# A GRU solved by repeated passes over chunks of the sequence: its seven early steps on a bfloat16 copy of W_hh, and a new order of the work around them

## The diff under test

Steps 3 to 9 multiply with an unscaled bfloat16 copy of W_hh and with a bfloat16 state. GpSimd copies three quarters of it, one behind each blind step, and VectorE the last quarter. The scale of W_hh, its float16 high half and the low half are made later, during steps 3 to 10 (the split into the low half moves from steps 3 to 10 to steps 5 to 10); the sums of magnitudes of the last quarter move from ScalarE to VectorE. GpSimd rounds the gates of x to bfloat16 for each of the steps 3 to 9, and scales the candidate's part of x one step at a time in steps 6 to 15. Three steps' x products run together in place of five, two more and step 5's in two halves around step 3's gates come before the loop, and those of steps 6 to 9 go into steps 3 to 7. Four small loads move from ScalarE's queue to the front of SyncE's, and `carry` behind W_hh. The magnitudes of w1 start at step 6, three pieces a step, in place of step 4, two a step.

```diff
...
@@ -105,8 +105,9 @@
     RING = 3
-    AHEAD = 8
-    TOGETHER = 5
+    AHEAD = 6
+    TOGETHER = 3
+    ROUGH = 6
     G3 = 3 * P
...
@@ -151,6 +152,7 @@
         by_c = sb("by_c", [P, P], F32)
+        by_h = sb("by_h", [P, P], BF16)
         carry_h = sb("carry_h", [P, P], F32)
@@ -182,6 +184,9 @@
         x_again = late[:, 0:KC * T].rearrange("p (k n) -> p k n", k=KC)
+        whh_rough = late[:, :].bitcast(BF16).rearrange("p (k j n) -> p k j n", k=KC, j=KC)
+        rough_gates = base[:, :, :].rearrange("p i n -> p (i n)")[:, 0:ROUGH * G3 // 2].bitcast(BF16)\
+            .rearrange("p (i n) -> p i n", i=ROUGH)
         w12t = stage[:, 0:KC * H].bitcast(BF16).rearrange("p (j k n) -> p j k n", j=2, k=KC)
...
@@ -296,33 +307,27 @@
-        X_JOBS = [(BLIND + i, 1) for i in range(2 * (STEPS - AHEAD))]
         X_MATMULS = KC * KC
+        X_JOBS = {BLIND: [(6, 0), (6, 1)], BLIND + 1: [(7, 0)], BLIND + 2: [(7, 1), (8, 0)],
+                  BLIND + 3: [(8, 1), (9, 0)], BLIND + 4: [(9, 1)]}
         def x_home(i):
-            return bank[i] if i < AHEAD - 1 else x_bank[0] if i == AHEAD - 1 else x_bank[1 + i % 2]
+            return bank[{7: 5, 8: 6, 9: 5}.get(i, i)]
         def x_before(i):
-            return i - 1 if i > AHEAD - 1 else (5 if i == AHEAD - 1 else 0)
-        def x_part(t, late_part):
-            if (t, late_part) in X_JOBS:
-                n = X_JOBS.index((t, late_part))
-                return AHEAD + n // 2, n % 2
-            return None
-        def x_ready(t):
-            return [AHEAD + n // 2 for n in range(1, len(X_JOBS), 2) if X_JOBS[n][0] == t - 1]
-        READY = (4, 20, 34)
+            return {7: 6, 8: 7, 9: 8}.get(i, 0)
+        def to_take(t):
+            return [t + 1] if TOGETHER + 2 <= t + 1 < STEPS and t > BLIND else []
+        READY = (6, 20, 34)
         MEAN = (12, 26, 40)
         AT_ONCE = 2
-        SPLIT_AT = (3, 3, 4, 4, 5, 5, 6, 6, 7, 8, 9, 10)
+        SPLIT_AT = (5, 6, 6, 7, 7, 8, 8, 9, 9, 10, 10, 10)
         LOG = MEAN[-1] + 1
@@ -333,7 +338,7 @@
             if i == 0:
-                return [m for m in (2 * since, 2 * since + 1) if 0 <= since < PIECES // 2]
+                return [m for m in range(3 * since, 3 * since + 3) if 0 <= m < PIECES]
             return [m for m in (3 * since, 3 * since + 1) if m < PIECES]
@@ -368,6 +373,10 @@
         def _(sp):
+            sp.dma_start(identf[:, :], ident).then_inc(small_in, 16)
+            sp.dma_start(b_in, b_rows).then_inc(small_in, 16)
+            sp.dma_start(b_to_in, b_to).then_inc(small_in, 16)
+            sp.dma_start(h_given[:, :, :], h0_t).then_inc(small_in, 16)
             sp.dma_start(xT[:, :, :], x_t.rearrange("(k p) n -> p k n", p=P)).then_inc(x_in, 16)
@@ -376,6 +385,7 @@
                 sp.dma_start(whh_raw[:, k, j, :], rows[k, :, j, :]).then_inc(whh_in[n], 16)
+            sp.dma_start(carry_h[:, :], carry).then_inc(carry_in, 16)
             for i, w in enumerate((w1, w2, w3)):
@@ -412,17 +422,30 @@
             last.then_inc(const_done, 1)
-            pool.wait_ge(small_in, 80)
+            pool.wait_ge(small_in, 64)
             pool.tensor_copy(identb[:, :], identf[:, :]).then_inc(const_done, 1)
             pool.wait_ge(bias_sb, 1)
             pool.tensor_copy(gates[:, :, quarter(0)], bias[:, quarter(0)].unsqueeze(1).broadcast_to([P, STEPS, P]))\
                 .then_inc(hn_sb, 1)
-            def scale_x(first, places):
-                pool.wait_ge(x_sb, first + len(places))
-                pool.tensor_scalar(gates[:, places[0]:places[-1] + 1, quarter(XN)],
-                                   gates[:, places[0]:places[-1] + 1, quarter(XN)], C, None, ALU.mult)\
+            def round_roughly(k):
+                pool.wait_ge(whh_in[k], 16)
+                pool.tensor_copy(whh_rough[:, k, :, :], whh_raw[:, k, :, :]).then_inc(rough_by_pool, 1)
+            def round_gates(t):
+                pool.wait_ge(x_sb, t + 1)
+                pool.wait_ge(hn_sb, 1)
+                at_least(pool, first_ps, main_count.inputs(t) - ROUGH)
+                pool.tensor_copy(rough_gates[:, (t - BLIND) % ROUGH, :], gates[:, place(t), 0:G3])\
+                    .then_inc(rough_gates_done, 1)
+            def scale_x(s):
+                pool.wait_ge(inner_done, s + 1)
+                pool.wait_ge(scales_done, 1)
+                pool.tensor_scalar(gates[:, s, quarter(XN)], gates[:, s, quarter(XN)], C, None, ALU.mult)\
                     .then_inc(xn_scaled, 1)
@@ -535,6 +558,8 @@
                 s = place(t)
+                if BLIND < t + 1 < BASE:
+                    round_gates(t + 1)
                 if t and s == 0:
@@ -545,12 +570,14 @@
                     less_base(t, place(t + 1) == 0, place(t + 1), main_count.stored(t + 1 - STEPS))
+                if t + 1 == BLIND:
+                    round_roughly(t)
+                    round_gates(BLIND)
                 whole_state(t, BLIND <= t + 1 < LAST)
-                if t == BLIND - 1:
-                    pool.wait_ge(scales_done, 3)
-                    scale_x(0, [place(i) for i in range(AHEAD)])
-                for i in x_ready(t):
-                    scale_x(i, [place(i)])
+                if t < BLIND - 1:
+                    round_roughly(t)
+                if BASE - 4 <= t < BASE - 4 + STEPS:
+                    scale_x(t - BASE + 4)
                 if BASE <= t + 1 < LAST:
@@ -622,10 +649,14 @@
+                if c is main_count and t < BASE:
+                    pe.wait_ge(rough_gates_done, main_count.inputs(t))
+                    pe.matmul(all_sums(t)[:, HN:UPDATE, :], by_h[:, :], rough_gates[:, (t - BLIND) % ROUGH, 0:2 * P],
+                              start=True, stop=False, skip_group_check=True)
+                    pe.matmul(sums(t, UPDATE), by_h[:, :], rough_gates[:, (t - BLIND) % ROUGH, 2 * P:],
+                              start=True, stop=False, skip_group_check=True)
+                    return
                 if c is main_count:
-                    if t < STEPS:
-                        pe.wait_ge(x_sb, t + 1)
                     at_least(pe, gates_kept, c.stored(min(t - 4, LAST - 1)))
@@ -654,6 +685,8 @@
+                if t == BASE:
+                    pe.wait_ge(carry_in, 16)
                 pe.wait_ge(old_done, t)
...
@@ -734,29 +770,32 @@
                         to_row(rowm[:, KC + 1:KC + 2], max_done, 1)
-                    if k == 1 and i == TOGETHER - 1:
-                        everywhere(P, 1)
                 if k == 0:
-                    pe.wait_ge(small_in, 80)
+                    pe.wait_ge(small_in, 64)
                     pe.matmul(shift_bank[:, :], b_to_in, b_in, start=True, stop=True, skip_group_check=True)\
                         .then_inc(bias_ps, 1)
+                if k == 1:
+                    everywhere(P, 1)
             x_matmuls(TOGETHER, None)
-            x_matmuls(TOGETHER + 1, 0)
-            to_row(rowm[:, KC:KC + 1], max_done, 2)
-            x_matmuls(TOGETHER + 1, 1)
-            everywhere(P + 1, 2)
-            for i in range(TOGETHER + 2, AHEAD):
-                x_matmuls(i, None)
-            pe.wait_ge(scales_done, 3)
-            pe.wait_ge(hn_sb, 1)
-            for t in range(BLIND - 1, MAIN):
+            x_matmuls(TOGETHER + 1, None)
+            pe.wait_ge(by_h_done, 1)
+            x_matmuls(TOGETHER + 2, 0)
+            put_gates(BLIND, main_count)
+            x_matmuls(TOGETHER + 2, 1)
+            for t in range(BLIND, MAIN):
                 s, mode = place(t), kind(t)
                 if t == BLIND:
-                    pe.wait_ge(whh_hi_done, KC + 1)
-                if mode != "blind":
-                    pe.wait_ge(change_done, main_count.inputs(t))
-                    first_products(t, change_hi[:, t % RING, :], whh_hi).then_inc(first_ps, 1)
-                    update_products(t, change_hi[:, t % RING, :], whh_hi).then_inc(update_ps, 1)
+                    pe.wait_ge(rough_by_pool, BLIND)
+                    pe.wait_ge(rough_by_dve, 2)
+                if t == BASE:
+                    pe.wait_ge(hi_by_act, 2)
+                    pe.wait_ge(hi_by_dve, 2)
+                pe.wait_ge(change_done, main_count.inputs(t))
+                state, w = (rough_change(t), whh_rough) if mode == "coarse" else (change_hi[:, t % RING, :], whh_hi)
+                first_products(t, state, w).then_inc(first_ps, 1)
+                update_products(t, state, w).then_inc(update_ps, 1)
+                if t == BLIND:
+                    to_row(rowm[:, KC:KC + 1], max_done, 2)
                 if t in MEAN:
@@ -767,14 +806,16 @@
                     update_products(t - 1, change_hi[:, (t - 1) % RING, :], whh_lo).then_inc(rest_ps, 1)
-                if (job := x_part(t, 0)) is not None:
+                for n, job in enumerate(X_JOBS.get(t, [])):
                     x_matmuls(*job)
+                    if t == BLIND and n == 0:
+                        everywhere(P + 1, 2)
+                if t + 1 == BASE:
```

(152 more changed lines are left out.)

## What the kernel has to compute

```python
def cell(h, x):                        # one step of the GRU, T = 512 tokens, 4 sequences, D = 512
    gi = x @ W_ih + b_ih
    gh = h @ W_hh + b_hh
    i_r, i_z, i_n = jnp.split(gi, 3, axis=-1)
    h_r, h_z, h_n = jnp.split(gh, 3, axis=-1)
    r = jax.nn.sigmoid(i_r + h_r)
    z = jax.nn.sigmoid(i_z + h_z)
    n = jnp.tanh(i_n + r * h_n)
    h_new = (1.0 - z) * n + z * h
    return (h_new, h_new)
...
def _linear_bit(x, w, g):              # H = 2048 hidden columns
    xq = _act_quant(_rmsnorm(x, g))    # rounded to 8 bits by the token's largest value
    wq = _ternary_quant(w)             # round(tanh(w / mean|w|)) * arctanh(mean|w|)
    return jnp.einsum('bsd,od->bso', xq, wq)
swish = jax.nn.silu(_linear_bit(y, w1, g1))      # y: the states of the GRU
x_v = _linear_bit(y, w2, g2)
out = x + _linear_bit(swish * x_v, w3, g3)
```

## The kernel as it stood

| what | value |
|---|---|
| median of 3 runs | 247.76 us (246.99 to 247.9) |
| the profiled execution's own time | 248.53 us |
| its span, slowest core (all cores 242.2 to 246.7) | 246.7 us |
| granted TensorE clock of the cores | 0.903 to 0.947 |
| TensorE matmul busy | 174.2 us (71%) |
| VectorE busy | 166.8 us (68%) |
| ScalarE busy | 145.2 us (59%) |
| GpSimd busy | 104.0 us (42%) |

### Its profile

How to read it: one execution, slowest core, us unless ns; L and a number is a source line. 1 busy time by engine, 2 the same in 40 slices (tenths; PEclk the granted TensorE clock), 3 DMA queues, 4 the chain that set the end, 5 groups by cost and what they waited for, 6 DMA issues and landing times.

```text
span 246.7 us, 7979 instructions; the slowest of 8 cores (242.2 to 246.7 us)
## 1 busy us (share of the span) xinstructions
PE 174.2 (71%) x3214; PEld 116.2 (47%) x3214; DVE 166.8 (68%) x476; ACT 145.2 (59%) x384; POOL 104.0 (42%) x224
## 2 busy tenths in 40 slices
PE   0299987696578887677877767874727716886890
PEld 0134434354457666566766656663525413343350
DVE  0013485878767887987788888567656765789831
ACT  2005554457686887876567797538565643678710
POOL 0001224344344434555555555338882902485200
PEclk9999999799999999999999999799785575999598
DMA  6999999800000466510054555000000000000011
GB/s 187 267 337 339 267 255 260 199 20 0 3 4 3 130 185 172 150 59 3 3 149 126 179 154 174 3 3 18 14 17 13 16 8 11 0 0 5 0 43 50
DMA packets 9223, 23.59 MB, mean 96 GB/s; under 512 B 1100, under 2 KB 3028, under 8 KB 9052
## 3 DMA queue, kind: packets, MB, share of 16 engines
q1 hardware_dynamic: 8716, 22.68, 31.6%
q10 hardware_dynamic: 464, 0.35, 0.5%
HBM read 21.98 MB, written 0.52 MB: 91 GB/s over the span
## 4 chain that ended last, share of the span: by engine, by line
DVE 25%; POOL 22%; PE 22%; issue 15%; ACT 7%; DMA 5%; SPq 1%; POOLq 1%; DVEq 0%; ACTq 0%
PE banks L609 7%; PE banks L651 6%; POOL room_a L442 5%; POOL share_old L432 5%; DVE change_flat L1060 5%; POOL states L452 4%; DMA stage<-w_ih 4%; PE banks L704 4%; DVE change_hi L1064 3%; DVE share_new L1045 2%; DVE late L1185 2%; ACT reset L846 2%; DVE inner L1037 2%; PE banks L634 2%; POOL at L488 1%
## 5 line engine op out<-in xcount | busy, mean ns | idle before, releaser
L651 PE MATMUL banks<-whh_hi,change_hi 128*32 128x256 f16 x752 | 31.3, 288 | 41.4 <-DVE change_hi L1064 40.3
L651 PEld LDWEIGHTS banks<-whh_hi,change_hi 128*32 128x32 f16 x752 | 16.6, 99 | 54.2 <-DVE change_hi L1064 51.1
L609 PE MATMUL banks<-stage 128*32 128x384 f32 x320 | 32.0, 541 | 10.7 <-DMA stage<-w_ih 10.7
L432 POOL TENSOR_TENSOR share_old<-update,states 128x128 f32<-128x128 f32 x45 | 21.1, 468 | 40.4 <-ACT update L848 38.1
L452 POOL TENSOR_TENSOR states<-share_new,share_old 128x128 f32<-128x128 f32 x50 | 22.7, 455 | 35.9 <-DVE change_flat L1060 33.1
L846 ACT ACTIVATE reset<-banks 128x128 f32<-128x128 f32 x47 | 13.0, 276 | 42.0 <-PE banks L651 42.0
L963 ACT ACTIVATE raw<-raw,at 128x512 f32<-128x512 f32 x48 | 31.7, 710 | 0.0
L634 PE MATMUL banks<-gates,identf 128*128 128x256 f32 x60 | 23.6, 478 | 0.0
L956 ACT ACTIVATE scr<-raw 128x512 f32<-128x512 f32 x38 | 23.3, 617 | 0.0
L609 PEld LDWEIGHTS banks<-stage 128*32 128x32 f32 x320 | 11.3, 119 | 25.3 <-issue 24.2
L1120 DVE TENSOR_SCALAR stage<-raw 128x512 bf16<-128x512 f32 x48 | 22.9, 476 | 0.0
(11 more groups left out here) (158 smaller groups left out, 363.8 us busy)
## 6 DMA issues: line engine op xcount, KB each, us to landing
raw<-w SPq DMA_DIRECT2D x24, 512.0 KB, 5.0
stage<-w_ih SPq DMA_DIRECT2D x4, 768.0 KB, 12.8
stage<-w_hh SPq DMA_DIRECT2D x3, 768.0 KB, 18.9
gains<-g SPq DMA_DIRECT2D x1, 1024.0 KB, 24.4
stage<-w_hh SPq DMA_DIRECT2D x2, 384.0 KB, 21.4
stage<-x_t SPq DMA_DIRECT2D x1, 640.0 KB, 7.0
gains<-g SPq DMA_DIRECT2D x2, 256.0 KB, 22.1
stage<-x_res SPq DMA_DIRECT2D x1, 512.0 KB, 6.1
```

Source lines behind the costliest of these rows:

```text
L432: pool.tensor_tensor(share_old[:, :], update, before, ALU.mult).then_inc(old_done, 1)
L609: return pe.matmul(x_home(i)[tile(j), P:], xT[:, k, tile(place(i))], wih[:, k, j, :], start=(k == 0), stop=(k == KC - 1), skip_group_check ...
L651: last = pe.matmul(all_sums(t)[tile(j), HN:UPDATE, :], state[:, tile(k)], w[:, k, j, 0:2 * P], start=False, stop=False, skip_group_check=True)
```

## A guess before measuring

A serial chain, x product then steps, was taken to bound the kernel: about 5 us gained by step 4, 1.5 us given back, step 10 near 63 us, the end about 3.7 us earlier; 244.0 us, range 241.4 to 247.0.

## Measured

New time over old: 1.0178, so slower.

| | before | changed |
|---|---|---|
| median of 4 runs | 247.61 us | 251.94 us (250.56 to 252.34) |
| ratio | | 1.0178, 95% interval 1.0147 to 1.021 |
| the profiled execution's own time | 248.53 us | 252.34 us |
| its span, slowest core | 246.7 us | 250.2 us |
| core 7's granted clock | 0.912 | 0.885 |

A forecast was written before the change was run, and what follows sets the result against it.

The forecast's parts named there:

- the start 4 us earlier: Before the first blind step: fewer x products ahead of it, less about 1 us for the small loads; 4 us gained.
- step 4's products 5 us earlier: Steps 3 and 4: float16 copy and gate scaling leave the chain; step 4's products move from 45.22 to near 40 us.
- 1.5 us given back on VectorE by step 10: Steps 4 to 10: high-half copying and splits crowd VectorE, costing 1.5 us, so step 10 starts near 63 us.
- The copy of the high half: VectorE makes half of the high half in steps 4 and 5, at about 1.6 us each.
- the same work after step 10: After step 10 the work is unchanged, so only how much earlier than 66.88 us its products start counts.
- forecast low only for step 6's x product: After step 3, behind idle TensorE time, step 6's whole x product may run at 174 ns a row: 3 to 5.5 us.
- 48 rows fewer ahead of step 0 are 4 us: Start: x products of three steps together, not five, drop 48 rows at 84 ns each: 4.0 us or more.
- The loads ahead: Front of the queue at the start: four small loads now ahead cost about 1 us.
- GpSimd's copies: Blind steps: three copies on GpSimd should take about 1.5 us each and hide.
- The strongest rival: GpSimd copies take 4.3 us each, the last some 5 us late for step 3; 249.5 us; chance of slower 0.08.
- VectorE's two quarter copies, sums and bound: Before step 3's candidate: VectorE's two halves, that quarter's sums and the bound cost about 3.5 us.

## Afterwards

### Why the prediction was wrong

The prediction was 244.0 us with a range of 241.4 to 247.0; the kernel took 251.94 us, 4.3 us more than before. The forecast had the start 4 us earlier, step 4's products 5 us earlier, and 1.5 us given back on VectorE by step 10.

**The main cause: the splits of W_hh into a low half, pushed into steps 5 to 10, fill VectorE.** The change makes the scaled high half late, and with it the twelve splits (0.84 us each, 1.68 for two), which now run beside the taking of x (0.54 us, in each of steps 4 to 8) and the step's own five operations. A coarse step of core 0 then takes 3.97 us, in which VectorE waits 0.33 us. With the splits left out the changed kernel took 246.91 us, 5.0 us less (5.5 by the ratios); the same cut in the kernel before the change gave only 0.5 us (247.21 to 246.71). The difference, 4.5 us (5.0 by the ratios), is as large as the whole loss. On core 7, the slowest in both profiled runs, step 4's input is only 0.2 us later than before and step 13's 6.0 us, so there too the loss comes in the steps and not at the start. Before the change the splits began at step 3, where products and gates were waited for. The copy of the high half, forecast at 1.6 us in each of steps 4 and 5, took 1.17, and the step that holds it without a split takes 3.45 us, against 3.25 to 3.36 without either, so it adds little.

**The step that failed most: 1.5 us given back to the crowded VectorE by step 10, and the same work after step 10.** On the median core the lead was 2.8 us at step 4's products and nothing at step 10's (66.3 us in both kernels), so 2.8 us went back where 1.5 was forecast; by step 13 another 1.7 us was gone where the forecast put nothing. By stretches between the inputs of steps, 1.5 us went from 5 to 9, 1.1 from 9 to 10 and 1.7 from 10 to 13, and leaving out the splits won 2.0, 0.5 and 1.4 us there. The forecast counted the splits as work that mostly fits a gap; the gap after the transpose is about 1.3 us, and what stood in it was 2.2 us or more. Behind step 10 TensorE waits 1.15 us on core 0 for the last three splits.

**The lead of 5 us at step 4's products was over-sized.** Step 4's input came 4.7 us earlier on the median core (40.8 us), but its products started at 42.75 us, only 2.8 us earlier, because step 6's x product stands in front of them, the first part of it at the lower level of the clock (13 rows in 1.80 us on core 0, then 16 in 1.50). The splits have no part in that: without them the time from step 4's input to step 5's was 4.9 us, against 5.1 with them and 3.4 before the change. Putting step 5's half x product back ahead of step 3's gates only swaps the place of that cost (251.97 us).

**TensorE's clock, forecast low only for step 6's x product, cost more often.** With the gates' products in bfloat16 (0.28 and 0.22 us in place of 0.70 and 0.38) TensorE was busy 1.32 of 4 us on core 0 from 58 to 62 us (1.69 before the change, after a stretch at 3.17), and somewhere between 58 and 72 us the granted clock fell on all eight cores (0.50 to 0.55 over the lowest 4 us); before the change none fell there. The Trainium skill, page TensorE: Matmul & The Clock Gate, section What's actually happening, has it that "the default state is throttled, and activity releases the throttle"; the rows agree, since four idle float32 products in steps 7 and 8 kept 1.00 from 58 to 70 us on core 0. They shortened the step from 9 to 10 by 0.8 us, and then the clock fell at 70 to 74 us (0.57), where TensorE waits for the last splits; the kernel took 251.0 us, which its interval does not tell from the changed one. The crowded VectorE is not what brings the first fall: without the splits in the changed kernel all eight cores still fell, and without them in the kernel before none did. Whether the lighter products bring it, or the new places of the x products, was not tried. On core 7, whose clock fell a second time, step 12 took 4.1 us in place of 3.0, with products at the lower level:

```profile
78.31 1.04 PE L682 MATMUL banks<-whh_hi,change_hi 128*32 128x256 f16 x16
```

The seven other cores took 3.0 us for that step, as all eight did before the change.

**"48 rows fewer ahead of step 0 are 4 us" held in size on seven cores, by luck, and failed on the one that counts.** Two steps' x products are 64 rows (16 in each quarter of W_ih), not 48: the time from the first x product to step 0's gates fell by about 5 us on seven cores (14.1 to 15.7 before, 9.9 to 10.7 after), and a first product that starts 1.1 us later in the mean takes some of it back. In the profiled run the gates of step 0 were taken at 21.6 to 23.5 us on seven cores (25.5 to 27.7 before), but at 27.7 us on core 7, the slowest. There W_ih's first quarter landed last (13.46 us), and TensorE took 174 ns a row until near 24 us, against 94 ns or less from 17 us on core 0. With the first block 40 rows long again, no core was late in the profiled run. In each of the five profiled runs with the short block the slowest core was one of these late starters. The kernel's time is a maximum over eight cores, so a gain that one core in eight does not get is no gain.

**The loads ahead, forecast at 1 us, cost 2.2 to 2.4.** The four small loads put ahead of x delay its issue from 0.73 to 2.55 us; with them back on ScalarE's queue the kernel took 249.49 us, 2.4 us less (2.2 by the ratios). The Trainium skill, page DMA: Bandwidth & Descriptors, section Issuing engines are not separate DMA queues, says that issuing from several engines saves only the sequencers' time, "usually small relative to the DMA itself". The trace agrees on what is saved, 1.8 us of issues and 1.6 us in the mean start of the first product; here that time stands in front of everything.

**What held.** GpSimd's copies took 1.47 to 1.52 us for 1,536 columns, as forecast from 1.25 us for 1,280, and hid: behind the third GpSimd was idle for 1.3 us. The strongest rival, copies of 4.3 us each, did not come. Two things ahead of step 3's products had no price in the forecast: GpSimd's rounding of step 3's gates (0.77 us, behind the taking of x) and step 5's half x product at the lower level of the clock (2.79 us). VectorE's two quarter copies, sums and bound took 3.6 us (1.32, 1.93 and 0.32), as forecast.

Still open: how the loads (2.2 to 2.4 us) and the late cores share the 4.3 us with the splits. The single cuts add up to more than the loss, and no run here made two of them together. The splits also do not explain where the forecast gain went: with the splits out of both kernels the changed one stands at 0.9954 and the other at 0.9978 of the kernel before, a difference inside the intervals, and step 13's input comes at 73.7 us in both. There the late cores, step 6's x product and the clock use up the lead, and their shares were not measured one by one.

### What to carry to other kernels

When a change starts a chain earlier by postponing side work, add up that work step by step on the engine that gets it, and compare with the wait it has to fit in there; here twelve splits of 0.8 us were nearly free where they stood and cost 5 us where they were moved. A lead is also worth only what the engine that needs it can start with: here the input of step 4 was early and its products were not. Here a kernel with lighter products also let the clock fall, so look at TensorE's busy time per stretch before making it lighter. And for a time that is the slowest of eight cores, judge a gain by the worst core's start, not by a typical core's.

### What the runs showed of the hardware that was not expected

At the start TensorE was busy without a pause and still slow: on core 7 of the changed kernel 24 rows, the bias product and 16 rows took 170 to 174 ns a row and twice the usual 1.12 us for the bias product, from 13.46 to past 22 us, while on core 0 the same sequence sped up after 3.9 us. The clock column reads 1.00 in both stretches, so at the very start the durations have to be read, not the column:

```profile
18.00:22.00 4.00, 4.00 (x18) 0.72 (x17) 0.69 (x1) 0.00 (x0) 1.25 (x1) 1.00 0.98 335
```

Those are 18 rows in 4 us on core 7; core 0 has 52 in the same stretch, also at 1.00. In the five profiled runs with 24 rows in the first block 14 of 40 cores were late, and on all 14 the bias product took 2.07 us, against 1.12 to 1.52 on the other 26; in the three with 40 rows (the kernel before, with and without its splits, and the changed one with the longer block) it took 1.12 us on all 24 cores. Whether the bias product, which uses 8 of the 128 rows of the array, is what keeps the late cores slow was not tried.
